# Local attention blocks of a hybrid model: score banks by row half, one bank for queries, keys and FF values, and another written order

## Chip, cores and metric

One Trainium2 chip, all eight cores, one launch. Every batch of four is computed on two cores (c and c + 4) that both do the local blocks in full. The metric is the device time in microseconds of the slowest core, median of several runs. TensorE is PE, ScalarE ACT, VectorE DVE, GpSimd POOL and SyncE SP in the profile.

## What is computed

Eight residual steps on x of shape (4, 512, 128), in float32. Two of them are the same stack of six local-attention layers, and that stack is the part that the change touches. Cut to what matters:

```python
def attn_layer(x, Wqkv, qs, ksc, Wo):              # 16 heads of 64, windows of 32
    q, k, v = split(x @ Wqkv)
    q, k = l2norm(q) * qs, l2norm(k) * ksc         # per head
    q = q * cos * scale + rotate_half(q) * sin * scale
    k = k * cos / scale + rotate_half(k) * sin / scale
    # each window of 32 queries sees the 64 keys of its own and the window before
    attn = softmax(where(mask, -max, 8 * q @ k.T), -1)
    return (attn @ v) @ Wo

def ffn_layer(x, g, bln, W1, b1, W2, b2):          # 128 -> 2 x 341 -> 128
    a, gate = split((layernorm(x) * g + bln) @ W1 + b1)
    return a * gelu(gate) @ W2 + b2

for i in range(6):                                 # shift: half of the channels move by one token
    x = attn_layer(shift_tokens(x), ...) + x
    x = ffn_layer(shift_tokens(x), ...) + x
```

The other steps are small attentions (16 heads of 8), a linear attention and two SwiGLU layers.

## The kernel before

All stages are written by hand, engine by engine, with semaphores between them. `local_block` runs twice. Its work is cut into 24 tiles: 6 layers by 4 blocks of 128 tokens (TB = 4). Each tile has two calls m = 2n and 2n + 1, one for each half of the 16 heads; a call has 8 heads. For each call the engines do this:

- TensorE `project` (queries and keys, 512 columns each, bank pair PJ), ScalarE `square`, VectorE `sum_squares`, `rotate_straight` and `rotate_crossed` (the two products of the rotation), GpSimd `guard_sums`, `add_rotated` and `scale_rows`, ScalarE `log_of_sums` and `inverse_norms` for the norms.
- TensorE `turn_queries` and `turn_keys` (four transposes each, banks TQ and TK), ScalarE `keep_queries`, VectorE `keep_keys`.
- TensorE `score` (line 521): 32 products of 64 rows by 32 queries and 64 keys, two instructions each in float32. They add to a mask that ScalarE's `set_band` has put into the bank SB ahead of it. VectorE `row_maxima`, ScalarE `exponentials` (eight calls), VectorE `denominators` and `reciprocals`, GpSimd `normalise`, VectorE `turn_weights`, TensorE `weigh_values` (bank PO).
- Once for each window of 32 tokens (four a tile) TensorE `values` (line 532), ScalarE `keep_values`. The values are already multiplied by Wo: the stage ahead of the block makes these products (wvo) and stores them.

For each tile follows the FF part: `keep_out`, `turn_out`, `add_attention`, `centre`, `ff_square`, `variance`, `ff_log`, `ff_inverse`, `normed`, `scaled`, `gate`, `value` (both from w1, the values into the key bank TK), `gelu`, `gated`, `project_out`, `add_ff`. Gelu needs another function table on ScalarE than the exponential and the logarithm, so each tile loads two tables (lines 760 and 762). A tile's projection waits for `add_ff` of the tile four before it, its own block in the layer before.

The order on each engine is a loop of 29 rounds (TILES + 5). In round r the same list of calls runs for tiles r, r - 1, r - 2, r - 3 and r - 4, each where the tile exists; the ends are thus the same list with calls missing. A `yield` ends a half round; `weave` uses them to start the calls of the next stage (guests) on the same engines: from half round 33 of the first block and 41 of the second. In the first block GpSimd clears the guest's tiles there.

The banks of the 8 in PSUM before: PJ 0 and 1, TQ 2, TK 3, SB 4, VP (values) 5, PO 6, FB (the FF part) 7.

The score before: column group 32j takes row half j % 2, all into one bank.

Of the kernel before, what the change touches and what calls it, by code (L numbers as in the profile page):

```python
# [13 lines left out]
P = 128  # L14
# [11 lines left out]
TB = SEQ // P  # L26
# [239 lines left out]
def local_block(core, attention, before=None):  # L266
# [26 lines left out]
    ROUNDS = TILES + 5  # L293
    N_STEPS = 2 * ROUNDS
    TABLE_PARTS = 3
    PJ, TQ, TK, SB, VP, PO, FB = ps[:, 0:2, :], ps[:, 2, :], ps[:, 3, :], ps[:, 4, :], ps[:, 5, :], ps[:, 6, :], ps[:, 7, :]
# [4 lines left out]

    def tile(r, lag):

        n = r - lag
        return n if 0 <= n < TILES else None
# [88 lines left out]
    def gpsimd(pool):  # L394
# [54 lines left out]
        for r in range(ROUNDS):  # L449
            if (n := tile(r, 0)) is not None:  # L450
                guard_sums(2 * n)
            if (n := tile(r, 0)) is not None:
                add_rotated(2 * n)
            if (n := tile(r, 0)) is not None:
                scale_rows(2 * n)
            if (n := tile(r, 0)) is not None:
                guard_sums(2 * n + 1)
            yield
            if (n := tile(r, 1)) is not None:
                normalise(2 * n)  # L460
            if (n := tile(r, 0)) is not None:
                add_rotated(2 * n + 1)
            layer_tables(r)
            if (n := tile(r, 1)) is not None:
                normalise(2 * n + 1)
            if (n := tile(r, 0)) is not None:
                scale_rows(2 * n + 1)
            yield

    def tensor(pe):  # L470
# [13 lines left out]
        def turn_queries(m):  # L484
            pe.wait_ge(qkr_done.sem, qkr_done.at(m + 1))
            pe.wait_ge(q_kept.sem, q_kept.at(m))
            for j in range(4):
                last = pe.transpose(TQ[:, j * P:j * P + P], qkr[:, m % 2, 0, j * P:j * P + P], core.ident[:, :])  # L488
            last.then_inc(tq_ready.sem, 1)

        def turn_keys(m):
            pe.wait_ge(qkr_done.sem, qkr_done.at(m + 1))
# [8 lines left out]
            for j in range(4):  # L501
                last = pe.transpose(TK[:, j * P:j * P + P], qkr[:, m % 2, 1, j * P:j * P + P], core.ident[:, :])  # L502
            last.then_inc(tk_ready.sem, 1)

        def score(m):
            t, up = divmod(m % (2 * TB), 2)
            if m == 0:
                pe.wait_ge(tables_done.sem, tables_done.at(OWN_TABLES))
                pe.matmul(SB.rearrange("p (i c) -> p i c", i=2), core.ident16[:, :], band[:, None, :].to_broadcast([P, 2, TB * KEYS]),
# [93 lines left out]
        for r in range(ROUNDS):  # L603
            if (n := tile(r, 4)) is not None:
                project_out(n)
# [2044 lines left out]
```

## Time and profile before

| | us |
|---|---|
| median of 3 runs (1159.53 to 1160.22) | 1160.02 |
| the profiled execution, its own time | 1161.47 |
| its span on the slowest core (1) | 1159.7 |
| spans of the eight cores | 1148.5 to 1159.7 |
| busy, of the span: PE, DVE | 1049.1, 862.8 |
| busy, of the span: ACT, POOL | 892.5, 604.8 |

How to read it: an engine's busy time is the time in which at least one of its instructions runs. Instructions of ScalarE and VectorE overlap their neighbours a little, so that the time from one start to the next, the slot, is shorter than the duration shown; the slot is what an instruction costs its engine. The local blocks run from 120 to 540 us and from 623 to 1040 us of the span. A row of the order in time ends with the idle time before it and with what ended that, in square brackets.

### The profile page before, as it was taken

What the parts mean: (1) busy time and instruction counts of PE and PEld (TensorE: products, weight loads), DVE (VectorE), ACT (ScalarE), POOL (GpSimd) and SP (SyncE); (2) the same over time, 40 slices, a digit from 0 to 9 for tenths busy, and PEclk for the clock granted to TensorE, in tenths of its full rate; (3) what the DMA queues carried; (4) which work ended last, traced back from release to release, by engine and by line L of the source; (5) the groups of instructions that cost most, each with busy time, mean ns of one, the idle gap of its engine ahead of it and who ended that gap; (6) DMA issues with size and microseconds to landing.
All of it is one profiled execution on the core that took longest, in us unless ns stands there. A gap on an engine that the chain in (4) does not pass through costs nothing. (4 is left out here: it accounts for less than half of the span.)

```text
span 1159.7 us, 35256 instructions; the slowest of 8 cores (1148.5 to 1159.7 us)
## 1 busy us (share of the span) xinstructions
PE 1049.1 (90%) x14466; PEld 624.5 (54%) x14466; DVE 862.8 (74%) x1486; ACT 892.5 (77%) x2234; POOL 604.8 (52%) x504
## 2 busy tenths in 40 slices
PE   6797699999999999996795999999999999968697
PEld 2531256666666556664452466666666665644254
DVE  5572488989989898973654789899998989844372
ACT  4575379999999889994282699999999998964354
POOL 3020387767677867651021776777777776620020
PEclk9999799999999999996796999999999999978798
DMA  6932202011112100000322011111102000000020
GB/s 179 265 148 91 91 3 75 20 39 38 57 38 64 39 20 3 3 3 1 89 93 91 2 39 39 57 38 57 39 21 75 24 11 3 3 19 21 1 60 6
DMA packets 28528, 56.97 MB, mean 49 GB/s; under 512 B 4188, under 2 KB 20554, under 8 KB 24528
## 3 DMA queue, kind: packets, MB, share of 16 engines
q1 hardware_dynamic: 27336, 47.83, 13.4%
q10 hardware_dynamic: 1032, 6.88, 1.6%
q8 instruction: 115, 1.88, 0.7%
q14 instruction: 45, 0.37, 0.1%
HBM read 46.00 MB, written 8.59 MB: 47 GB/s over the span
## 5 line engine op out<-in xcount | busy, mean ns | idle before, releaser
L416 POOL TENSOR_TENSOR ra<-ra,rb 128x1024 f32<-128x1024 f32 x96 | 226.7, 2362 | 52.2 <-DVE rb L818 52.2
L532 PE MATMUL ps<-wvo,z 128*32 128x512 f32 x1536 | 204.7, 604 | 1.4 <-ACT vs L662 1.4
L482 PE MATMUL ps<-wq,z 128*128 128x512 f32 x384 | 190.6, 620 | 13.0 <-DVE rb L818 8.6
L427 POOL TENSOR_TENSOR qkr<-ra,inv 128x1024 f32<-128x1024 f32 x96 | 182.6, 1903 | 6.7
L683 ACT ACTIVATE pr<-ps,neg 128x64 f32<-128x64 f32 x768 | 167.2, 333 | 3.2 <-DVE neg L793 0.2
L662 ACT ACTIVATE vs<-ps 128x512 f32<-128x512 f32 x192 | 116.6, 607 | 18.9 <-PE ps L532 18.4
L824 DVE TENSOR_REDUCE ssq<-sq 128x16 f32<-128x1024 f32 x96 | 116.5, 1214 | 19.7 <-ACT sq L654 19.6
L435 POOL TENSOR_TENSOR pn<-pr,rden 128x512 f32<-128x512 f32 x96 | 100.1, 1043 | 47.9 <-DVE rden L799 47.7
L810 DVE TENSOR_TENSOR ra<-ps,rope 128x1024 f32<-128x1024 f32 x96 | 116.6, 1215 | 8.4 <-ACT sq L654 8.4
L548 PEld LDWEIGHTS ps<-vs,pt 128*32 128x32 f32 x2976 | 87.4, 110 | 56.6 <-issue 53.7
L818 DVE TENSOR_TENSOR rb<-ps,rope 128x1024 f32<-128x1024 f32 x96 | 116.4, 1212 | 0.0
L654 ACT ACTIVATE sq<-ps 128x1024 f32<-128x1024 f32 x96 | 98.1, 1022 | 23.0 <-PE ps L482 22.7
L482 PEld LDWEIGHTS ps<-wq,z 128*128 128x128 f32 x384 | 69.6, 202 | 67.6 <-issue 55.8
L521 PE MATMUL ps<-kt,qt 64*32 64x64 f32 x6144 | 105.5, 218 | 0.4 <-issue 0.4
L548 PE MATMUL ps<-vs,pt 128*32 128x128 f32 x2976 | 101.8, 273 | 0.6 <-DVE pt L839 0.4
L521 PEld LDWEIGHTS ps<-kt,qt 64*32 64x32 f32 x6144 | 90.1, 107 | 20.7 <-issue 13.8
L420 POOL TENSOR_SCALAR ssq<-ssq 128x16 f32<-128x16 f32 x96 | 23.4, 244 | 148.4 <-DVE ssq L824 148.4
L793 DVE TENSOR_REDUCE neg<-ps 128x8 f32<-128x512 f32 x96 | 65.8, 685 | 38.6 <-PE ps L521 38.2
L1658 DVE TENSOR_REDUCE nm<-ps 128x1 f32<-128x512 f32 (+3 forms) x128 | 65.7, 581 | 21.7 <-PE ps L1348 21.6
L829 DVE COPY kt<-ps 128x512 f32<-128x512 f32 x96 | 65.8, 685 | 6.9 <-PE ps L502 5.6
L833 DVE TENSOR_REDUCE den<-pr 128x8 f32<-128x512 f32 x96 | 65.4, 681 | 4.2 <-ACT pr L683 2.8
L488 PE MATMUL ps<-ident,qkr 128*128 128x128 f32 x384 | 61.2, 283 | 7.2 <-POOL qkr L427 7.2
(318 smaller groups left out, 1941.7 us busy)
## 6 DMA issues: line engine op xcount, KB each, us to landing
wvo<-wvo_scratch SPq DMA_DIRECT2D x12, 1024.0 KB, 5.0
wq<-in_L_ffn_Wqkv SPq DMA_DIRECT2D x12, 1024.0 KB, 5.2
wvo_scratch<-pt ACTq DMA_DIRECT2D x6, 1024.0 KB, 6.8
w<-in_L_ffn_W SPq DMA_DIRECT2D x12, 341.0 KB
pt<-in_L_ffn_Wqkv SPq DMA_DIRECT2D x6, 512.0 KB, 8.2
pt<-in_L_ffn_Wo SPq DMA_DIRECT2D x6, 512.0 KB, 10.4
w<-in_L_ffn_W SPq DMA_DIRECT2D x12, 128.0 KB
ks<-norm_key_pieces SPq DMA_DIRECT2D x9, 96.0 KB
```

Of the source, the lines that this page charges most:

```text
L416: pool.tensor_tensor(ra[:, m % 2, :, :], ra[:, m % 2, :, :], rb[:, :, :], ALU.add).then_inc(sum_done.sem, 1)
L427: pool.tensor_tensor(qkr[:, m % 2, :, :].rearrange("p s (h c) -> p (s h) c", c=HD), ra[:, m % 2, :, :].rearrange("p s (h c) -> p (s h) c", ...
L435: pool.tensor_tensor(pn[:, m % 2, :, :], pr[:, m % 2, :, :], rden[:, m % 2, :, None].to_broadcast([P, 8, KEYS]), ALU.mult).then_inc(pn_don ...
L482: pe.matmul(PJ[:, qk, :], z[:, tile_cols(n)], wq[l % 2][:, at:at + 512], start=True, stop=True).then_inc(pj_ready.sem, 1)
L521: last = pe.matmul(SB[32 * j:32 * j + 32, at:at + KEYS], qt[rows, m % 2, (2 * i + p) * TB + w, :], kt[rows, 4 * up + 2 * i + p, t * P + w ...
L532: last = pe.matmul(VP[32 * j:32 * j + 32, :], z[:, w * WIN:w * WIN + WIN], wvo[l % 2][:, j, :], start=True, stop=True)
L548: last = pe.matmul(PO[32 * w:32 * w + 32, t * P:t * P + P], pt[:, m % 2, i * TB + w, half, :], vs[:, v, 2 * up + i, :], start=up == 0 and ...
L662: act.activation(vs[:, w, :, :].rearrange("p u c -> p (u c)"), VP, ACT.Copy).then_inc(v_kept.sem, 1)
L683: last = act.activation(pr[:, m % 2, i, :], SB[:, i * KEYS:i * KEYS + KEYS], ACT.Exp, bias=neg[:, m % 2, i:i + 1])
L810: dve.tensor_tensor(ra[:, m % 2, :, :].rearrange("p s (h c) -> p s h c", c=HD), both, table, ALU.mult)
L818: dve.tensor_tensor(rb[:, :, :].rearrange("p s (h e c) -> p s h e c", h=8, e=2), swapped, table, ALU.mult).then_inc(rope_done.sem, 1)
L824: dve.tensor_reduce(ssq[:, m % 2, :], sq[:, :, :].rearrange("p s (h c) -> p (s h) c", c=HD), AX.X, ALU.add).then_inc(ss_done.sem, 1)
```

## The change

The score writes into two banks (3 and 4, 256 columns in each): the bank is given by the row half e, and in each column group j both row halves work. Which head goes where changes with it, so wvo's order of parts (`by_parity`) changes in the stage ahead. Queries, keys and FF values share bank 2, with waits for it. The straight and the crossed rotation swap places. The table of the exponential is loaded ahead of the first call that needs it, not right after gelu. The loop covers rounds 5 to 18 with another order; rounds before and after it are written out call by call on each engine (10 and 20 half rounds, cut here). The number of half rounds, and so the guests' places, stay. No DMA changes. For the order of a round and the waits, the diff:

```diff
+    FIRST_ROUND, LAST_ROUND = 5, 19
-    PJ, TQ, TK, SB, VP, PO, FB = ps[:, 0:2, :], ps[:, 2, :], ps[:, 3, :], ps[:, 4, :], ...
+    PJ, TQ, TK, SB, VP, PO, FB = ps[:, 0:2, :], ps[:, 2, :], ps[:, 2, :], ps[:, 3:5, 0:TB * KEYS], ...
 def gpsimd(pool):
+        for r in range(FIRST_ROUND, LAST_ROUND):
+            normalise(2 * (r - 2))
+            add_rotated(2 * (r - 1) + 1)
+            scale_rows(2 * (r - 1) + 1)
+            normalise(2 * (r - 2) + 1)
             yield
+            layer_tables(r)
+            guard_sums(2 * r)
+            add_rotated(2 * r)
+            scale_rows(2 * r)
+            guard_sums(2 * r + 1)
             yield
 def tensor(pe):
         def turn_queries(m):
             pe.wait_ge(qkr_done.sem, qkr_done.at(m + 1))
-            pe.wait_ge(q_kept.sem, q_kept.at(m))
+            n, up = divmod(m, 2)
+            if up == 0:
+                if n - 1 >= 0:
+                    pe.wait_ge(k_kept.sem, k_kept.at(2 * (n - 1) + 2))
+                if 0 <= n - 3 < TILES:
+                    pe.wait_ge(fm_done.sem, fm_done.at(3 * (n - 3) + 3))
+            else:
+                pe.wait_ge(k_kept.sem, k_kept.at(2 * n + 1))
         def turn_keys(m):
             pe.wait_ge(qkr_done.sem, qkr_done.at(m + 1))
...
+            pe.wait_ge(q_kept.sem, q_kept.at(2 * n + 1))    # even m; 2 * n + 2 for odd m
         def score(m):
-            for i in range(2):
-                for w in range(TB):
-                    for j in range(4):
-                        p, e = divmod(j, 2)
+            for w in range(TB):
+                for j in range(4):
+                    p, i = divmod(j, 2)
+                    for e in range(2):
                         rows = slice(64 * e, 64 * e + 64)
-                        at = (i * TB + w) * KEYS
-                        last = pe.matmul(SB[32 * j:32 * j + 32, at:at + KEYS], qt[rows, m % 2, (2 * i + p) * TB + w, :],
-                                         kt[rows, 4 * up + 2 * i + p, ...], start=False, ...)
+                        c = 2 * (i ^ e) + p
+                        last = pe.matmul(SB[32 * j:32 * j + 32, e, w * KEYS:w * KEYS + KEYS], qt[rows, m % 2, c * TB + w, :],
+                                         kt[rows, 4 * up + c, ...], start=False, ...)
         def values(v):
+            if w % TB == 0 and v >= WINDOWS:
+                pe.wait_ge(z_ffn.sem, z_ffn.at(v // TB - TB + 1))
+        project(0, 0)
+        project(0, 1)
+        values(0)
+        values(1)
+        project(1, 0)
+        project(1, 1)
+        values(2)
+        values(3)
+        project(2, 0)
...
+        for r in range(FIRST_ROUND, LAST_ROUND):
+            score(2 * (r - 2) + 1)
+            turn_queries(2 * (r - 1))
+            project_out(r - 4)
+            values(4 * (r - 1) + 1)
+            turn_out(r - 3)
+            turn_keys(2 * (r - 1))
+            project(2 * r, 0)
+            project(2 * r, 1)
+            centre(r - 3)
+            score(2 * (r - 1))
+            values(4 * (r - 1) + 2)
             yield
+            variance(r - 3)
+            turn_queries(2 * (r - 1) + 1)
+            values(4 * (r - 1) + 3)
+            turn_keys(2 * (r - 1) + 1)
+            project(2 * r + 1, 0)
+            project(2 * r + 1, 1)
+            gate(r - 3)
+            value(r - 3)
+            weigh_values(2 * (r - 2))
+            values(4 * r)
+            weigh_values(2 * (r - 2) + 1)
             yield
 def scalar(act):
+        for r in range(FIRST_ROUND, LAST_ROUND):
+            log_of_sums(2 * (r - 1))
+            square(2 * (r - 1) + 1)
+            inverse_norms(2 * (r - 1))
+            act.preload_act_table(ACT.Gelu)
+            gelu(r - 4)
+            set_band(2 * (r - 2) + 1)
+            keep_values(4 * (r - 1))
+            act.preload_act_table_set("natural_log_exp_and_others")
+            log_of_sums(2 * (r - 1) + 1)
+            keep_queries(2 * (r - 1))
+            keep_out(r - 3)
+            exponentials(2 * (r - 2) + 1)
+            inverse_norms(2 * (r - 1) + 1)
             yield
+            set_band(2 * (r - 1))
+            keep_values(4 * (r - 1) + 1)
+            ff_square(r - 3)
+            square(2 * r)
+            keep_values(4 * (r - 1) + 2)
+            ff_log(r - 3)
+            keep_queries(2 * (r - 1) + 1)
+            ff_inverse(r - 3)
+            exponentials(2 * (r - 1))
+            scaled(r - 3)
+            keep_values(4 * (r - 1) + 3)
             yield
 def vector(dve):
         def rotate_straight(m):
-            dve.tensor_tensor(ra[:, m % 2, :, :]..., both, table, ALU.mult)
+            dve.tensor_tensor(ra[:, m % 2, :, :]..., both, table, ALU.mult).then_inc(rope_done.sem, 1)
         def rotate_crossed(m):
-            dve.tensor_tensor(rb[:, :, :]..., swapped, table, ALU.mult).then_inc(rope_done.sem, 1)
+            dve.tensor_tensor(rb[:, :, :]..., swapped, table, ALU.mult)
+        for r in range(FIRST_ROUND, LAST_ROUND):
+            reciprocals(2 * (r - 2))
+            sum_squares(2 * (r - 1) + 1)
+            rotate_crossed(2 * (r - 1) + 1)
+            gated(r - 4)
+            rotate_straight(2 * (r - 1) + 1)
+            row_maxima(2 * (r - 2) + 1)
+            add_ff(r - 4)
+            add_attention(r - 3)
+            keep_keys(2 * (r - 1))
+            denominators(2 * (r - 2) + 1)
             yield
+            reciprocals(2 * (r - 2) + 1)
+            turn_weights(2 * (r - 2))
+            row_maxima(2 * (r - 1))
+            rotate_crossed(2 * r)
+            rotate_straight(2 * r)
+            normed(r - 3)
+            sum_squares(2 * r)
+            keep_keys(2 * (r - 1) + 1)
+            turn_weights(2 * (r - 2) + 1)
+            denominators(2 * (r - 1))
             yield
 in the stage ahead (wvo's products):
+    by_parity = lambda a: a.rearrange("p v (up e c) -> p e (v up) c", e=2, c=P)
-                    act.activation(wvo[l][:, 2:4, :], ps[:, 3:5, :], ACT.Copy)
+                    act.activation(by_parity(wvo[l][:, 2:4, :]), ps[:, 3:5, :].rearrange("p e (u c) -> p e u c", c=P), ACT.Copy)
```

The exponentials, the maxima and the band copy read or write the same elements in the two banks, by as many instructions of the same size as before; the first band goes in with two products of 256 columns instead of one of 512. The old loops with their `tile(r, lag)` conditions go.

## Rows read from the trace of the kernel before

**Rows 1.** Windows, one round: length; busy us of PE, PEld, DVE, ACT, POOL; clock; DMA.

```profile
748.27:764.36 16.09, 16.09 (x276) 10.20 (x273) 14.56 (x25) 15.26 (x42) 11.64 (x10) 1.00 0.01 4
```

**Rows 2.** TensorE in time order, second block: start us, us, what, count.

```profile
760.62 1.10 PE L521 MATMUL ps<-kt,qt 64*32 64x64 f32 x64
761.65 0.66 PE L488 MATMUL ps<-ident,qkr 128*128 128x128 f32 x4
762.14 0.83 PE L588 MATMUL ps<-fm,w 128*128 128x128 f32 x6
...
763.35 1.06 PE L532 MATMUL ps<-wvo,z 128*32 128x512 f32 x8
764.34 0.33 PE L556 MATMUL ps<-ident,zt 128*128 128x128 f32 x1
...
767.99 1.06 PE L532 MATMUL ps<-wvo,z 128*32 128x512 f32 x8
768.87 1.06 PE L548 MATMUL ps<-vs,pt 128*32 128x128 f32 x32
...
776.71 1.10 PE L521 MATMUL ps<-kt,qt 64*32 64x64 f32 x64
```

**Rows 3.** Waits from 725 to 870 us: total us, times, longest.

```profile
ACT fq L704 <- PE ps L566: 2.3, 9, 0.3
```

**Rows 4.** Windows of 20 ns, score instructions alone (x: those in flight).

```profile
776.74:776.76 0.02, 0.02 (x4) 0.02 (x8) 1.00 0.00 0
...
776.80:776.82 0.02, 0.02 (x8) 0.02 (x12) 1.00 0.00 0
...
776.86:776.88 0.02, 0.02 (x12) 0.02 (x9) 1.00 0.00 0
```

**Rows 5.** Groups by shape, 725 to 870 us: count, busy us, mean ns.

```profile
L521 PE MATMUL ps<-kt,qt 64*32 64x64 f32 x1152 | 19.8, 218 | 0.0
...
L521 PEld LDWEIGHTS ps<-kt,qt 64*32 64x32 f32 x1152 | 16.9, 107 | 2.9 <-issue 1.8
...
L482 PEld LDWEIGHTS ps<-wq,z 128*128 128x128 f32 x72 | 12.6, 195 | 8.6 <-issue 8.6
```

**Rows 6.** ScalarE in time order, second block.

```profile
758.62 1.28 ACT L760 ACT_TABLE_LOAD   x1
759.92 0.87 ACT L723 ACTIVATE gl<-ps,ffc 128x128 f32<-128x128 f32 x3
760.81 1.28 ACT L762 ACT_TABLE_LOAD   x1
```

**Rows 7.** VectorE in time order, first block, from gated on.

```profile
405.67 0.86 DVE L856 SCALAR_TENSOR_TENSOR fm<-ps,ffc,gl 128x128 f32<-128x128 f32 x3 [0.39 <-ACT gl L723]
406.45 1.21 DVE L818 TENSOR_TENSOR rb<-ps,rope 128x1024 f32<-128x1024 f32 x1
407.58 0.68 DVE L793 TENSOR_REDUCE neg<-ps 128x8 f32<-128x512 f32 x1
408.18 0.71 DVE L862 SCALAR_TENSOR_TENSOR z<-ps,ffc,za 64x128 f32<-64x128 f32 x2
```

**Rows 8.** Windows, start and drain of the first block.

```profile
120.00:198.20 78.20, 69.20 (x985) 38.34 (x986) 58.81 (x84) 53.38 (x143) 51.56 (x39) 0.89 0.09 33
...
507.50:540.20 32.70, 24.19 (x369) 17.13 (x365) 14.77 (x39) 23.52 (x59) 5.94 (x5) 0.88 0.01 2
...
135.00:140.00 5.00, 4.41 (x17) 1.59 (x21) 1.13 (x2) 0.59 (x1) 4.24 (x2) 0.50 0.00 0
```

**Rows 9.** First waits of VectorE, then of TensorE, in the first block.

```profile
124.77 1.23 DVE L810 TENSOR_TENSOR ra<-ps,rope 128x1024 f32<-128x1024 f32 x1 [4.69 <-ACT sq L654]
...
127.18 3.78 PE L482 MATMUL ps<-wq,z 128*128 128x512 f32 x4 [3.65 <-DVE rb L818]
```

**Rows 10.** A guest's memset on GpSimd, then TensorE's wait.

```profile
389.56 3.51 POOL L1208 MEMSET ks<- 128x4096 f32 x1
...
399.46 0.66 PE L502 MATMUL ps<-ident,qkr 128*128 128x128 f32 x4 [1.93 <-POOL qkr L427]
```

More of the change, by code:

```diff
@@ new lines, in tensor @@
+        turn_queries(5)
+        variance(0)
+        values(11)
+        turn_keys(5)
+        yield
+        project(7, 0)
+        project(7, 1)
+        gate(0)
+        value(0)
+        weigh_values(2)
+        values(12)
+        weigh_values(3)
+        yield
+        score(5)
+        turn_queries(6)
+        project_out(0)
+        values(13)
+        turn_keys(6)
+        turn_out(1)
+        project(8, 0)
+        project(8, 1)
+        yield
+        score(6)
+        turn_queries(7)
@@ new lines, in tensor @@
+        score(35)
+        turn_queries(36)
+        project_out(15)
+        values(73)
+        turn_keys(36)
+        turn_out(16)
+        project(38, 0)
+        project(38, 1)
+        yield
+        centre(16)
+        score(36)
+        variance(16)
+        values(74)
+        weigh_values(34)
+        values(75)
+        turn_queries(37)
+        yield
+        project(39, 0)
+        project(39, 1)
+        turn_keys(37)
+        weigh_values(35)
+        gate(16)
+        value(16)
@@ new lines, in tensor @@
+        values(76)
+        yield
+        score(37)
+        project_out(16)
+        turn_queries(38)
+        values(77)
+        turn_out(17)
+        turn_keys(38)
+        project(40, 0)
+        project(40, 1)
+        yield
+        score(38)
+        centre(17)
+        turn_queries(39)
+        weigh_values(36)
+        values(78)
+        variance(17)
+        turn_keys(39)
+        yield
+        project(41, 0)
+        project(41, 1)
+        weigh_values(37)
+        gate(17)
+        value(17)
@@ new lines, in tensor @@
+        value(18)
+        values(84)
+        weigh_values(39)
+        yield
+        score(41)
+        turn_queries(42)
+        project_out(18)
+        values(85)
+        turn_out(19)
+        project(44, 0)
+        project(44, 1)
+        turn_keys(42)
+        yield
+        centre(19)
+        values(86)
+        score(42)
+        turn_queries(43)
+        variance(19)
+        values(87)
+        turn_keys(43)
+        yield
+        project(45, 0)
+        project(45, 1)
+        values(88)
@@ new lines, in tensor @@
+        weigh_values(40)
+        gate(19)
+        value(19)
+        values(89)
+        yield
+        weigh_values(41)
+        score(43)
+        turn_queries(44)
+        project_out(19)
+        values(90)
+        turn_keys(44)
+        project(46, 0)
+        project(46, 1)
+        yield
+        turn_out(20)
+        score(44)
+        values(91)
+        turn_queries(45)
+        centre(20)
+        values(92)
+        variance(20)
+        yield
+        turn_keys(45)
+        project(47, 0)
@@ new lines, in tensor @@
+        project(47, 1)
+        values(93)
+        score(45)
+        gate(20)
+        value(20)
+        yield
+        weigh_values(42)
+        weigh_values(43)
+        project_out(20)
+        turn_queries(46)
+        turn_out(21)
+        values(94)
+        centre(21)
+        yield
+        turn_keys(46)
+        variance(21)
+        score(46)
+        turn_queries(47)
+        values(95)
+        turn_keys(47)
+        gate(21)
+        yield
+        weigh_values(44)
+        value(21)
```

911 lines of the change are left out of this document (737 added, 174 removed).

## The prediction

> **What bounds the kernel now.** I went from the busy time in 40 slices to the windows of one round each, then to the order of time on TensorE, and last to the ends of the local blocks. The reader is to see this. In a steady round TensorE is busy for all of its 16.09 us, ScalarE for 15.26, VectorE for 14.56, GpSimd for 11.64 [rows 1]. The same score call comes back 16.09 us later [rows 2]. So the round lasts as long as TensorE's calls in a row, and ScalarE has 0.8 us less to do: that is all that a shorter TensorE queue can win. ScalarE's small waits are for TensorE: the FF logarithm waits 2.3 us in nine rounds, 0.25 each [rows 3]. The ends are another matter. In the first 78.2 us of a block TensorE is busy for 69.2, part of it at half clock (0.50 in the window from 135 to 140), VectorE for 58.8 and ScalarE for 53.4 [rows 8]; TensorE waits 3.65 us for the second projection's rotation [rows 9]. In the last 32.7 us ScalarE is busy for 23.5 [rows 8].
>
> **The score, the one edit that shortens an engine's work.** One call is 64 instructions (1152 in 18 calls, [rows 5]) and takes 1.03 us to the start of the next work [rows 2]. Before, column groups 0 and 2 use the upper row half and 1 and 3 the lower, so four tiles of the array work, all into one bank. After, both halves work in each column group, each half into its own bank, so eight tiles work. In slices of 20 ns the instructions in flight at the start of a call go from 4 to 8 to 12 in steps of 0.06 us [rows 4]: four tiles start one instruction each every 0.06 us. Eight tiles would need 8 x 0.06 = 0.48 us for 64, the lower bound. What else could set the pace is the issue of instructions and loads. At 776.80 twelve loads are in flight [rows 4], each lasts 107 ns [rows 5] and the call began at 776.71, so a load starts at least every 10 ns: 0.64 us for 64. The call also has a start and an end of its own, some 0.1. So the slot is between 0.48 and 0.75 us if tiles set the pace, and 1.03 if they don't. I take 0.65, near the rate seen for loads: 0.38 less a call, 0.76 less a round.
>
> The Trainium skill ("TensorE: Matmul & The Clock Gate", the section on the wait of 56 ns) says that matmuls never start closer than about 25 ns however small. By that a call would need 64 x 25 = 1.6 us and no arrangement of tiles could help; the trace disagrees, since the call takes 1.03 us, 16 ns an instruction. What it would bring, a call that doesn't shorten, is rival 1 below.
>
> **What the new order costs TensorE.** Four-column work followed by full-width work holds the queue 0.99 us (values before the output transpose), followed by its own kind 0.88 [rows 2]: a change of tile shape costs about 0.1 us. The old round has nine such changes, the new one ten (score, queries, values, turn_out and on, score, values, variance, values, keys and on, weigh and values): +0.10. TensorE then needs 16.09 - 0.76 + 0.10 = 15.43 us.
>
> **ScalarE.** The two table loads of 1.28 us a round stay [rows 6]. Putting the exponential's table behind a band copy and a value copy moves a load, not its length, and both copies already run behind a load without another one: priced at nothing. All other calls are the same in number and shape, the band copy and the maxima over two banks too (512 columns as before; bounds -0.05 and +0.1 each, I take 0). So its floor stays 15.26. With TensorE at 15.43 and ScalarE at 15.26, each waiting for the other several times a round, I allow 0.07 of waits: a round of 15.5, 0.59 less. VectorE's 14.56 and GpSimd's 11.64 are still covered; if ScalarE were faster, VectorE's would be next.
>
> **Waits that are added.** Queries, keys and FF values now share bank 2. So turn_queries waits for the key copy of the call before and, for an even call, for gated; turn_keys waits for the query copy. Behind turn_queries on TensorE stand project_out, values, turn_out, turn_keys and both projections; for them wait VectorE (rotations) and ScalarE (square). Bank 2 in one round: four sets of transposes of 0.5 [rows 2], four copies of 512 columns at about 0.7 (the maxima's 0.68 over as many), value 0.8 and gated 0.86 [rows 7], 6.5 us and under 8 with hand-overs, of 15.5. The bank isn't full; only its place in the order can hurt. After gelu, gated (0.78 to the next start), the straight rotation (1.13, as the crossed one takes now), the maxima (0.6) and add_ff (0.71) [rows 7] must pass before turn_out, 3.3 us with hand-overs, while TensorE has score, queries, project_out and values to do, 0.65 + 0.5 + 0.8 + 1.0 = 2.95 [rows 2]. TensorE must therefore trail ScalarE a little; priced at nothing in the round, bound 0.4. The rotation order swap releases the bank of the projections after the same two instructions: nothing. values waits for z_ffn once a tile, satisfied a round earlier. The parity order of wvo in the stage ahead writes the same bytes by the same number of instructions: nothing, bound 0.2 us a layer's copy.
>
> **The ends.** At full pace TensorE runs from 198.2 (tile 5's projection) to 507.5, 309.3 us or 19.2 rounds; 19.2 x 0.59 = 11.4 us a block. The start: values run in the gaps, so that TensorE has work while the first rotations run, and its clock comes up earlier. The 78.2 us can't go under VectorE's 58.8 plus the 4.7 until the first square [rows 9], 63.5, and needn't exceed 78.2; I take 70, about half of the room: 8 less. The drain: 32.7 us with 23.5 of ScalarE; the last tile's chain of table loads and FF calls remains. I take 3 less (bounds 0 and 6). The guest's memset of 3.51 us on GpSimd makes TensorE wait 1.93 us for scaled rows [rows 10]; a shorter round leaves GpSimd 0.6 us less slack, so +0.6 once.
>
> **Sum.** A block: -11.4 - 8 - 3 = -22.4. Two blocks and the guest: -44.8 + 0.6 = -44.2. The profiled execution took 1161.5 us (span 1159.7): 1117.3. The median of the runs is 1.5 lower: 1116 us.
>
> **Rivals.**
> 1. The score doesn't shorten, as loads set its pace. A load of 128 columns takes 195 ns and one of 32 takes 107 [rows 5], 0.92 ns a column, so 29 ns for 32 columns; if the loads of one row half follow one another, 64 x 29 / 2 = 0.93 us, close to the call's 1.03. Against it: twelve in flight at once with a length that doesn't grow. Then each round is 0.1 longer: +1.9 - 11 = -9.1 a block, 1142 us. The same page of the Trainium skill, section on LDWEIGHTS, gives columns / 1.2 ns, 27 ns for 32; by it the call would take 0.85 us of loads. Chance 0.15.
> 2. The score shortens, but the waits around the shared bank and add_ff give most back: with the bound of 0.4 a round is 15.9. -0.19 x 19.2 - 11 = -14.6 a block: 1131 us. For it: two engines within 0.2 us of each other. Against: bank 2 is half empty. Chance 0.13.
> 3. Slower: turn_queries of the even call stands behind gated, gated behind gelu, gelu behind a table load (1.28 + 0.87 + 0.86 = 3.0 us, [rows 6, 7]), all of them now ahead of TensorE's projections. If TensorE stops there 1.0 us a round on top of rival 1, 38.4 x 1.0 - 18 = +20: 1180 us. It decides from 0.5 us a round on. Against: gelu stands early in ScalarE's round, and only with an unshortened score does this reach the wrong side. Chance 0.10.
>
> **Numbers.** My forecast, a score slot between 0.5 and 0.8 and rounds up to 15.7, has 0.62 and spans about 1100 to 1129. The range 1098 to 1148 takes in most of it and of rivals 1 and 2, some 0.8. About 0.2% is what a measurement can tell from no change here; rivals 1 and 2 are far on the faster side. Faster 0.87, within 0.2% 0.03, slower 0.10.
>
> **What would show it.** A score call's slot near 0.65 us and its instructions in flight rising by eight, not four; a round of 15.5 us in the windows with ScalarE at 15.2 or more busy; the table loads still 1.28 each; tile 5's projection some 70 us after the first; last add_ff some 398 us after the first projection, not 420. I'm wrong if the slot stays 1.03, if TensorE's idle before turn_queries or turn_out passes 0.4 us a round, or if the ends keep their length.

## The result: 20 us less, not 44

The changed kernel takes 1139.24 us (median of 4 runs, 1137.54 to 1143.87); the kernel before took 1159.78 us beside it (1159.23 to 1160.22). The ratio is 0.983 [0.980, 0.986]. A second session of the same file gave 0.983 [0.980, 0.987] (experiment 9). So the direction and the range held, and the size was less than half of what was forecast. All comparisons here leave out runs in which the cores of one die or of both had a lower clock.

The head of the page after, with the score's group and its two big neighbours, and the score's group before:

```profile
span 1142.1 us, 35385 instructions; the slowest of 8 cores (1127.6 to 1142.1 us)
...
PE 1032.6 (90%) x14468; PEld 597.8 (52%) x14468; DVE 861.4 (75%) x1486; ACT 873.4 (76%) x2234; POOL 606.2 (53%) x504
...
L639 PE MATMUL ps<-wvo,z 128*32 128x512 f32 x1536 | 208.5, 607 | 4.7 <-ACT vs L999 4.4
...
L583 PE MATMUL ps<-wq,z 128*128 128x512 f32 x384 | 185.3, 605 | 7.5 <-issue 4.1
...
L626 PE MATMUL ps<-kt,qt 64*32 64x64 f32 x6144 | 82.7, 224 | 4.3 <-ACT ps L1027 2.3
```

```profile
L521 PE MATMUL ps<-kt,qt 64*32 64x64 f32 x6144 | 105.5, 218 | 0.4 <-issue 0.4
```

TensorE is busy for 16.5 us less in all. The score's products are as many as before (6144), and their group fell from 105.5 to 82.7 us busy. The profiled run took 1143.87 us, the longest of its four, and the profile before was of a run of 1161.47.

One round of the first block in time order on TensorE (start, length, line, what, count), answering to [rows 2]:

```profile
299.62 0.86 PE L626 MATMUL ps<-kt,qt 64*32 64x64 f32 x64
300.41 0.66 PE L596 MATMUL ps<-ident,qkr 128*128 128x128 f32 x4
...
305.30 0.86 PE L626 MATMUL ps<-kt,qt 64*32 64x64 f32 x64
...
315.31 0.86 PE L626 MATMUL ps<-kt,qt 64*32 64x64 f32 x64
```

The slot of a score call is 300.41 - 299.62 = 0.79 us; it was 1.03. The round is 315.31 - 299.62 = 15.69 us; it was 16.09. TensorE has no gap in this round and one of 0.20 us in the next, as their windows say (length; busy us of PE, PEld, DVE, ACT, POOL; clock; DMA), answering to [rows 1]:

```profile
299.62:315.31 15.69, 15.69 (x275) 9.71 (x271) 14.57 (x25) 14.70 (x41) 10.96 (x9) 1.00 0.24 84
315.31:331.00 15.69, 15.49 (x271) 9.68 (x271) 14.29 (x24) 14.44 (x40) 11.93 (x9) 1.00 0.01 2
```

ScalarE, forecast to stay at 15.26 and to be nearly the bound, is at 14.4 to 14.7. Its calls have their old lengths; it is the new order that does it, since the same order with the old score has 14.69 (experiment 5). In time order the calls overlap better; first two of them before, on core 1, then the changed kernel:

```profile
756.48 0.28 ACT L672 ACTIVATE inv<-ssq 128x16 f32<-128x16 f32 x1
756.79 0.31 ACT L676 ACTIVATE inv<-inv,small 128x16 f32<-128x16 f32 x1
```

```profile
310.70 0.65 ACT L999 ACTIVATE vs<-ps 128x512 f32<-128x512 f32 x1
311.18 0.28 ACT L1009 ACTIVATE inv<-ssq 128x16 f32<-128x16 f32 x1
311.35 1.02 ACT L991 ACTIVATE sq<-ps 128x1024 f32<-128x1024 f32 x1
312.27 0.30 ACT L1013 ACTIVATE inv<-inv,small 128x16 f32<-128x16 f32 x1
312.58 1.28 ACT L1167 ACT_TABLE_LOAD   x1
313.88 0.88 ACT L1060 ACTIVATE gl<-ps,ffc 128x128 f32<-128x128 f32 x3
314.65 0.60 ACT L1027 ACTIVATE ps<-bandf 128x512 f32<-128x512 f32 x1
```

Gelu costs 0.77 to the next start, where the table load behind it made that 0.89 [rows 6]; and a square now stands between log_of_sums and inverse_norms, so that log_of_sums costs 0.17 to the next start, where it was 0.31. These two make some 0.26 of the 0.56 us that ScalarE is busy less in this round; what makes the rest I didn't follow. TensorE alone is the bound; ScalarE, the next one (14.57 on the mean of the two windows, as much as VectorE in the first), is about a microsecond behind.

The start of a block, windows of the changed kernel (first row: from its first projection to tile 5's, answering to the first of [rows 8]):

```profile
121.41:191.84 70.43, 66.44 (x1001) 33.95 (x1002) 58.02 (x83) 53.64 (x145) 49.52 (x36) 0.98 0.16 51
...
126.40:131.40 5.00, 4.04 (x20) 0.99 (x20) 2.99 (x4) 2.42 (x6) 2.68 (x3) 1.00 0.00 1
131.40:136.40 5.00, 4.26 (x23) 1.28 (x24) 2.99 (x4) 2.03 (x5) 4.35 (x3) 1.00 0.00 0
```

This is 70.4 us with 66.4 of TensorE and a clock of 0.98, where it was 78.2 (78.0 from the first projection itself) with 69.2 and 0.89 [rows 8]. TensorE idles 4.0 us instead of 9.0, and its clock is at the upper level (2.4 GHz) from 126.4 on, with values calls between the projections; before it was 0.50, the lower level (1.2 GHz), in the window from 135 to 140.

**Where the time went.** Each block cut at the starts of its first projection, of turn_out for tiles 0, 16 and 23, and at the end of the last add_ff, on the slowest core of each profile (us; worked out from the order in time):

```
                        start   0 to 16  16 to 23   end    block
before, block 1         45.65   261.21   102.85    10.27   419.98
before, block 2         44.49   257.59   104.27    10.65   417.00
after,  block 1         38.07   256.18   102.54    10.98   407.77
after,  block 2         39.17   252.16   106.55    10.99   408.87
loop_drain, block 1     37.39   254.55   104.14    10.59   406.67
loop_drain, block 2     37.40   251.40   104.59    10.13   403.52
```

The blocks give 12.2 and 8.1 us, against 22.4 forecast for each. The time outside the blocks is 2.7 us longer on these cores (over the eight cores it is 311.4 to 322.7 us before and 314.2 to 325.4 after, so this is no more than cores differ), and 20.3 - 2.7 is the difference of the two spans, 1159.7 - 1142.1. The start gave 7.6 and 5.3; the sixteen rounds 5.0 and 5.4, where 16 x 0.40 is 6.4; the drain and the end nothing in block 1 and minus 2.6 in block 2. The last two rows are of an experiment below.

### The profile page after: what moved, and what is told of

Same layout as the page of the kernel before. It is cut to its first block, busy times and chain, and to the rows that moved or that the text cites. A ratio compares the mean times of both kernels' runs of the same rounds, so it can differ in the third digit from the quotient of the medians.

```text
span 1142.1 us, 35385 instructions; the slowest of 8 cores (1127.6 to 1142.1 us)
## 1 busy us (share of the span) xinstructions
PE 1032.6 (90%) x14468; PEld 597.8 (52%) x14468; DVE 861.4 (75%) x1486; ACT 873.4 (76%) x2234; POOL 606.2 (53%) x504
## 4 chain that ended last, share of the span: by engine, by line
PE 51%; DVE 6%; ACT 4%; issue 2%; DMA 2%; POOL 1%; SPq 0%; DVEq 0%; ACTq 0%; POOLq 0%
PE ps L639 10%; PE ps L583 9%; PE ps L655 5%; PE ps L626 4%; PE ps L607 3%; PE ps L596 3%; PE ps L695 2%; PE ps L682 2%; PE ps L689 2%; PE ps L673 1%; PE ps L669 1%; DMA qs<-latent_query_pieces 1%; PE ps L663 1%; PE ps L3301 1%; PE ps L2747 1%
## 5 line engine op out<-in xcount | busy, mean ns | idle before, releaser
L639 PE MATMUL ps<-wvo,z 128*32 128x512 f32 x1536 | 208.5, 607 | 4.7 <-ACT vs L999 4.4
L583 PE MATMUL ps<-wq,z 128*128 128x512 f32 x384 | 185.3, 605 | 7.5 <-issue 4.1
L1404 DVE TENSOR_TENSOR rb<-ps,rope 128x1024 f32<-128x1024 f32 x96 | 116.7, 1215 | 17.5 <-ACT sq L991 17.4
L655 PE MATMUL ps<-vs,pt 128*32 128x128 f32 x2976 | 105.6, 275 | 0.6 <-DVE pt L1425 0.6
L655 PEld LDWEIGHTS ps<-vs,pt 128*32 128x32 f32 x2976 | 83.2, 110 | 34.0 <-issue 31.2
L583 PEld LDWEIGHTS ps<-wq,z 128*128 128x128 f32 x384 | 66.1, 192 | 64.7 <-issue 52.1
L626 PE MATMUL ps<-kt,qt 64*32 64x64 f32 x6144 | 82.7, 224 | 4.3 <-ACT ps L1027 2.3
L626 PEld LDWEIGHTS ps<-kt,qt 64*32 64x32 f32 x6144 | 66.9, 105 | 32.3 <-ACT ps L1027 15.5
L1378 DVE TENSOR_REDUCE neg<-ps 128x8 f32<-128x512 f32 x96 | 65.7, 684 | 18.2 <-PE ps L626 18.1
L1425 DVE STREAM_TRANSPOSE pt<-pn 128x512 f32<-128x512 f32 x96 | 66.0, 693 | 2.4 <-POOL pn L430 2.2
```

The lines of the kernel that those rows point to most:

```text
L583: pe.matmul(PJ[:, qk, :], z[:, tile_cols(n)], wq[l % 2][:, at:at + 512], start=True, stop=True).then_inc(pj_ready.sem, 1)
L626: last = pe.matmul(SB[32 * j:32 * j + 32, e, w * KEYS:w * KEYS + KEYS], qt[rows, m % 2, c * TB + w, :], kt[rows, 4 * up + c, t * P + w * W ...
L639: last = pe.matmul(VP[32 * j:32 * j + 32, :], z[:, w * WIN:w * WIN + WIN], wvo[l % 2][:, j, :], start=True, stop=True)
L655: last = pe.matmul(PO[32 * w:32 * w + 32, t * P:t * P + P], pt[:, m % 2, i * TB + w, half, :], vs[:, v, 2 * up + i, :], start=up == 0 and ...
L1404: dve.tensor_tensor(rb[:, :, :].rearrange("p s (h e c) -> p s h e c", h=8, e=2), swapped, table, ALU.mult)
```

## The experiments

Each expectation names its own theories (T1 and T2 for short).

**1. One row half after the other.** Same banks, same order of the round; only the order of the 32 products in a call differs, so that the products of one row half, on four tiles, stand ahead of those of the other.

```diff
-            for w in range(TB):
-                for j in range(4):
-                    p, i = divmod(j, 2)
-                    for e in range(2):
+            for e in range(2):
+                for w in range(TB):
+                    for j in range(4):
+                        p, i = divmod(j, 2)
```

> The changed kernel, but each score call does all products of the upper row half first and then all of the lower, so that four tiles of the array work at a time instead of eight. Theory 1 (the whole gain of the round comes from eight tiles at once): the call's slot goes back from 0.79 us to 1.03, the round from 15.69 to 16.2, the time from 1139 to about 1155 us or slower than the changed kernel by some 16 us. Theory 2 (the gain comes from the new order, the score is shorter for another reason, such as the new order of operands): slot 0.8, time unchanged.

Measured: 1148.7 and 1149.5 us, ratio 0.990 [0.988, 0.992]. In time order:

```profile
704.77 0.99 PE L626 MATMUL ps<-kt,qt 64*32 64x64 f32 x64
705.70 0.66 PE L596 MATMUL ps<-ident,qkr 128*128 128x128 f32 x4
```

The slot is 0.93, not 1.03, and the time some 9 us longer than the changed kernel's. The theory had the sign and missed the size, as the edit doesn't hold the call to four tiles. Slices of 20 ns of this call (x behind the busy time of PE: products in flight), and below them the fullest of the call before [rows 4]:

```profile
704.96:704.98 0.02, 0.02 (x15) 0.02 (x10) 1.00 0.00 0
...
705.22:705.24 0.02, 0.02 (x27) 0.02 (x12) 1.00 0.00 0
```

```profile
777.24:777.26 0.02, 0.02 (x18) 0.02 (x11) 1.00 0.00 0
```

For its first 0.25 us the call has no more in flight than the call before had at the same places (15 at 0.2 us in both), though this half has a bank of its own: a bank of its own alone doesn't quicken it. Then 27 are in flight, where four tiles held 18 at most before, so products of the other half must be running beside those of the first. I read the 0.10 between 0.93 and 1.03 as this overlap. The 0.14 that is left to 0.79 is then the least that eight tiles from the start are worth, not all of it; no run holds the call to four tiles with two banks.

**2. One row half inside a window.** Again only the order of the products: within each window the upper half's four, then the lower's.

```diff
-                for j in range(4):
-                    p, i = divmod(j, 2)
-                    for e in range(2):
+                for e in range(2):
+                    for j in range(4):
+                        p, i = divmod(j, 2)
```

> The changed kernel with another order inside a score call: for each window the four column groups of the upper row half, then the four of the lower, instead of upper and lower in turn. Still eight tiles. Theory 1 (the supply of instructions sets the pace, after those that stood ready): slot 0.79 us as now, time within 2 us of the changed kernel. Theory 2 (loads or products of neighbouring tiles hold each other up, by their order): the slot moves by 0.05 us or more, the time by 4 us or more.

Measured: 1138.87 us, 0.981 [0.980, 0.983], slot 0.79. A new order of the eight tiles changes nothing, so it isn't neighbouring tiles that hold each other up. What holds the call up is seen in slices of 20 ns of one call of the changed kernel (x behind the busy time of PE: products in flight, then that of PEld: loads in flight), answering to [rows 4]:

```profile
315.32:315.34 0.02, 0.02 (x5) 0.02 (x6) 1.00 0.00 0
315.34:315.36 0.02, 0.02 (x8) 0.02 (x12) 1.00 0.00 0
...
315.44:315.46 0.02, 0.02 (x18) 0.02 (x21) 1.00 0.00 0
...
315.54:315.56 0.02, 0.02 (x32) 0.02 (x10) 1.00 0.00 0
...
315.62:315.64 0.02, 0.02 (x24) 0.02 (x2) 1.00 0.00 0
...
315.70:315.72 0.02, 0.02 (x17) 0.02 (x9) 1.00 0.00 0
```

Eight products start at once, as forecast. Up to 315.54 thirty-two products are in flight: they began within 0.23 us, some 7 ns apart on average, which is the pace of the prediction's lower bound (eight each 0.06 us, 0.24 for 32). Then the loads fall from 21 to 2 while products still run: the next loads come late, and the remaining 32 pairs go at a slower pace, (0.79 - 0.23) / 32 = 17 ns each with this pause and the call's end in it. The array has room there, so the pairs arrive too slowly.

The Trainium skill ("TensorE: Matmul & The Clock Gate", the section on the array as 16 blocks of 32x32) gives TensorE's queue a depth of 64 instructions. That would be 32 pairs of load and product, and the trace agrees with the place of the dip; that it is this queue running empty is my reading.

**3. Each product twice.** Leaves the number of calls, doubles the products: the scores are twice theirs, so the weights aren't the reference's.

```diff
-                for j in range(4):
+                for j in (0, 1, 2, 3, 0, 1, 2, 3):
```

> The changed kernel with each score product issued twice, 128 instructions a call instead of 64 (the scores are then not those of the reference). It gives the pace of the second 64 without a call's start and end. Theory 1 (after the first 32 pairs, which stood ready, TensorE's instruction supply sets the pace, 11 ns or more a load and product): slot 0.79 + 0.70 or more = 1.5 us. Theory 2 (the tiles set the pace, eight in 0.06 us, as the prediction's lower bound had it): 0.79 + 0.48 = 1.27 us. Theory 3 (loads of one row half follow one another, 29 ns each): 0.79 + 0.93 = 1.72 us.

Measured: 1247.98 us in one run. In time order:

```profile
704.86 1.48 PE L626 MATMUL ps<-kt,qt 64*32 64x64 f32 x128
706.27 1.06 PE L639 MATMUL ps<-wvo,z 128*32 128x512 f32 x8
...
715.60 0.74 PE L626 MATMUL ps<-kt,qt 64*32 64x64 f32 x51
717.53 1.01 PE L626 MATMUL ps<-kt,qt 64*32 64x64 f32 x77 [1.19 <-issue]
```

An undisturbed call takes 1.41, 0.62 more for 64 more pairs: 9.7 ns a pair, between the first two theories (0.70 and 0.48 more); 0.93 more, as the third had it, is far off. The deep dip is there once, after the first 32. So a call of 64 is 0.79 = 64 x 0.0097 plus 0.17 of its own; this splits what was measured and explains nothing by itself. And something new: TensorE stops for 1.2 us in the middle of a call and waits for nothing that the profile shows. The list of waits has this for the whole run (us, times, longest):

```profile
PE ps L626 <- issue: 34.0, 27, 2.2
```

**4. Half of the keys.** Only the first 32 of the 64 keys are multiplied; the other columns hold the mask alone. Half of the streamed columns, the same number of instructions.

```diff
-                        last = pe.matmul(SB[..., w * KEYS:w * KEYS + KEYS], qt[...], kt[..., t * P + w * WIN:t * P + w * WIN + KEYS], ...)
+                        last = pe.matmul(SB[..., w * KEYS:w * KEYS + WIN], qt[...], kt[..., t * P + w * WIN:t * P + w * WIN + WIN], ...)
```

> The changed kernel with each score product over the first 32 of its 64 keys (the other 32 columns keep the mask only): as many instructions and loads, half the columns. Theory 1 (the supply of instructions sets the pace): slot 0.75 to 0.79 us. Theory 2 (the tiles of the array do): the part that scales with columns halves, slot 0.79 - 0.24 = 0.55 us or less.

Measured: 1127.34 us in one run. A call in time order and in slices of 40 ns (two views of core 0):

```profile
707.27 0.76 PE L626 MATMUL ps<-kt,qt 64*32 64x32 f32 x64
707.95 1.06 PE L639 MATMUL ps<-wvo,z 128*32 128x512 f32 x8
```

```profile
701.74:701.78 0.04, 0.04 (x28) 0.04 (x31) 1.00 0.00 0
701.78:701.82 0.04, 0.04 (x32) 0.04 (x24) 1.00 0.00 0
...
701.90:701.94 0.04, 0.04 (x25) 0.04 (x3) 1.00 0.00 0
```

The slot is 0.69 in most calls (0.68 in this one): half of the columns are worth 0.10 of 0.79, so all of them some 0.2 (an estimate, if it goes on in a straight line). That is between the theories and nearer to T1. The dip in the loads (31 to 3) stays. The number of instructions, which this edit keeps, carries most of the call.

**5. The new order with the old score.** Banks, score and wvo's parts as before; the round's order, the added waits, the written ends and the place of the table load as after.

```diff
-    PJ, TQ, TK, SB, ... = ps[:, 0:2, :], ps[:, 2, :], ps[:, 2, :], ps[:, 3:5, 0:TB * KEYS], ...
+    PJ, TQ, TK, SB, ... = ps[:, 0:2, :], ps[:, 2, :], ps[:, 3, :], ps[:, 4, :], ...
```

> The new order on every engine, but the score of before in its one bank 4, queries and keys in banks 2 and 3 (the added waits stay), and wvo's old order of parts. Theory 1 (the new order saves nothing in a round, since TensorE is full; the score alone does): slot 1.03 us, round 14.11 + 2.06 = 16.2 us, 0.1 more than before; with the start's gain of 6 us a block the time is about 1155 us. Theory 2 (the order itself shortens a round): below 16.0, time 1140 to 1148 us.

Measured: 1159.41 us, 0.999 [0.997, 1.000]. The slot is 1.03 again and the round 16.17. With the score taken off, 16.17 - 2.06 = 14.11, and the changed kernel has 15.69 - 1.58 = 14.11 too; the kernel before has 14.03. So the order costs 0.08 a round (forecast: 0.10). The start gives 6 us a block, and the longer rounds and the drain (tiles 16 to 23 take 106.2 and 107.3 us on core 2, before 103.0 and 104.0 on the same core) take it back. The order alone is worth nothing; it is the shorter score that pays.

**6. The new banks in the old order.** The score of after and the shared bank, in the loop of before, with the waits that the sharing needs there.

```diff
 def value(n):
+            pe.wait_ge(q_kept.sem, q_kept.at(min(2 * (n + 2) + 2, STEPS)))
```

> The score in two banks and the shared bank 2, but the order of before on every engine, with its loops, its ends and its places of the tables. TensorE's calls would need 16.09 - 0.48 = 15.6 us a round. Theory 1 (the old order cannot use it: the FF values must now wait until ScalarE has copied the queries out of bank 2, which is 0.6 us later in the trace of before than the place of the values): round between 16.1 and 16.5, time 1155 to 1172 us. Theory 2 (the banks alone give the gain of the round): round 15.6, time about 1141 us.

Measured: 1197.51 us, 1.033 [1.030, 1.036], far above both theories. In time order, core 5:

```profile
311.90 0.83 PE L581 MATMUL ps<-fh,w 128*128 128x128 f32 x6
313.32 0.90 PE L589 MATMUL ps<-fh,w 128*128 128x128 f32 x6 [0.59 <-ACT qt L673]
```

The slot is 0.79 here too, and yet the round is 16.73. `value` starts 1.42 us after `gate`, where it took 0.67 before: it waits for the query copy out of the bank that it writes, and ScalarE has its table loads and gelu around that time. The keys' transposes, which wait for a query copy too, start 0.94 us after project_out, where it was 0.67. The two make 1.0 of the 1.1 us between this round and the one that the score alone would give. So it is the sharing that costs in the old order, and the new banks need the new order. The sharing is nearly free in the new order. In the old one a round that the score alone would bring to 16.09 - 0.48 = 15.61 lasts 16.73, and the kernel is 37 us slower than the one before.

**7. The exponential's table right behind gelu.** The changed kernel with that one line back in its old place, at every gelu.

```diff
             gelu(r - 4)
+            act.preload_act_table_set("natural_log_exp_and_others")
             set_band(2 * (r - 2) + 1)
             keep_values(4 * (r - 1))
-            act.preload_act_table_set("natural_log_exp_and_others")
             log_of_sums(2 * (r - 1) + 1)
```

> The changed kernel with the exponential's table loaded right behind each gelu, as before. Theory 1 (only a load's place moves, 1.28 us either way): within 2 us of the changed kernel. Theory 2 (the band copy ahead of the load lets the odd score call start 1.3 us earlier, and that call is near the bound): the score waits for its band, the round grows from 15.69 by up to 1 us, the time by up to 30 us.

Measured: ratio 1.029 [1.021, 1.037], 1181.9 us in the profiled run. ScalarE in time order, TensorE in time order, and TensorE's list of waits, all on the slowest core:

```profile
699.78 0.87 ACT L1060 ACTIVATE gl<-ps,ffc 128x128 f32<-128x128 f32 x3
700.67 1.28 ACT L1169 ACT_TABLE_LOAD   x1
701.97 0.60 ACT L1027 ACTIVATE ps<-bandf 128x512 f32<-128x512 f32 x1
```

```profile
700.23 1.06 PE L655 MATMUL ps<-vs,pt 128*32 128x128 f32 x32
702.62 0.86 PE L626 MATMUL ps<-kt,qt 64*32 64x64 f32 x64 [1.34 <-ACT ps L1027]
```

```profile
PE ps L626 <- ACT ps L1027: 47.6, 36, 2.7
```

The band copy stands behind the load, 1.28 us later, and the score of the odd call waits 1.34 us for it in a full round, 36 times in all: the round is 17.09 instead of 15.69, more than the theory allowed. This line is worth 4.6% of the time by the ratios (some 40 us by the profiled runs), more than the whole change. The step that priced it at nothing was wrong: it asked whether a copy can stand behind a load, and not who waits for that copy.

**8. The loop's order at both ends.** The written start and drain replaced by the list of the loop, calls without a tile left out. The beginning of TensorE's part:

```diff
         project(0, 0)
         project(0, 1)
-        values(0)
-        values(1)
+        yield
         project(1, 0)
         project(1, 1)
-        values(2)
-        values(3)
-        project(2, 0)
-        project(2, 1)
+        values(0)
         yield
...
```

> The changed kernel without the written-out ends: the loop's own list of calls runs for all rounds, with calls of tiles that do not exist left out. Theory 1 (the written start gains 6 us a block over the loop, the written drain gains nothing, since it takes 19.3 us from tile 19's output transpose to tile 20's where the loop takes 15.7): start 6 us later, drain 0 to 6 us shorter, time between 1139 and 1151 us. Theory 2 (both ends gain, and without them the drain is longer by some 5 us a block too): 1155 us or more.

Measured: 1146.32 us, 0.987 [0.985, 0.990]. The start is longer by 4.7 us in block 1 and 2.6 in block 2 on core 5 (42.8 and 41.8), the drain is no worse (103.6 and 104.4 from tile 16 to 23, the last part 1.4 shorter). TensorE waits 3.65 us for the second projection's rotation as before, and its granted clock is 0.66 and 0.70 in the two windows of 5 us from 125.63 on, where the written start has 1.00 from 126.4.

**9. The written start, the loop's order from there on.** An edit of the drain alone; some of TensorE's part:

```diff
-        turn_keys(36)
         turn_out(16)
+        turn_keys(36)
         project(38, 0)
         project(38, 1)
-        yield
         centre(16)
         score(36)
-        variance(16)
         values(74)
-        weigh_values(34)
-        values(75)
-        turn_queries(37)
         yield
+        variance(16)
+        turn_queries(37)
+        values(75)
+        turn_keys(37)
...
```

> The changed kernel with its written start and its loop, but the loop's own list of calls to the end in place of the 20 written half rounds. From the runs so far: the written drain takes 102.4 us from tile 16's output transpose to tile 23's in the first block and 106.5 in the second, the loop's 103.7 in both, and what comes after is 1.4 shorter. Theory 1 (the written drain gives nothing in the first block and costs 3 to 4 us in the second, where the next stage's calls run beside it): 1134 to 1137 us. Theory 2 (the written start only pays with the written drain): 1139 us or more.

Measured: 1134.68 us, 0.978 [0.976, 0.980]. It beats both kernels. Then it ran again, and so did the changed kernel itself beside it on one chip:

> The version with the written start and the loop's drain once more, beside the changed kernel. Theory 1 (the written drain costs about 4 us, most of it in the second block): 3 to 6 us under the changed kernel in the same call. Theory 2 (the difference seen was between chips): the same within 1.5 us.

> The changed kernel itself, on the same chip as the next one, so that the two can be told apart: ratio to before 0.983 as before, 1137 to 1141 us.

Measured: 0.979 [0.977, 0.981] and 0.983 [0.980, 0.987], with runs of 1135.6 to 1138.3 us for the one and 1137.8 to 1139.4, once 1149.5, for the other. The intervals overlap a little; both times the loop's drain came out ahead, by 4 to 6 us the first time (the changed kernel's time being of another session) and by 2 (medians) to 5 (ratios) the second. The reason shows in the second block of the changed kernel (core 2), in a written round:

```profile
907.02 0.60 PE L607 MATMUL ps<-ident,qkr 128*128 128x128 f32 x4
908.23 1.08 PE L655 MATMUL ps<-vs,pt 128*32 128x128 f32 x32 [0.61 <-DVE pt L1425]
...
911.76 0.86 PE L626 MATMUL ps<-kt,qt 64*32 64x64 f32 x64
913.19 0.93 PE L695 MATMUL ps<-fm,w 128*128 128x128 f32 x6 [0.57 <-DVE fm L1442]
```

TensorE comes to the weights and to gated's output too early. This round lasts 17.0 us and the next 17.4 (18.5 on core 5), where the loop's list has 15.69 for both and 16.6 for the one in which the guests begin. In block 1 the written drain is 1.6 us shorter from tile 16 to 23, in block 2 it is 2.0 longer (the table above). Counted from tile 15's output transpose, where the two orders part, to the end of the block, and on the median of eight cores, the written drain takes 0.2 us less in block 1 and 3.0 more in block 2. The changed kernel as it stands gives away some 3 us there.

## Why the prediction was right in direction and wrong in size

- **The bound.** TensorE's calls in a row made the round before and make it after; that held. The score's slot was the right lever: without it the change is worth nothing (experiment 5), and without the new order it costs 37 us (experiment 6).
- **The slot of the score** is one of the two terms that failed: 0.65 forecast, 0.79 measured. The lower bound 0.48 took the tiles' pace, and the 0.65 took the rate of loads at the very start of a call, at least one each 10 ns, with 0.1 of start and end left out of it. The rate held (9.7 ns a pair in experiment 3), and the call's own share is 0.17, not under 0.1. Within a call the pace isn't even: the first 32 products came at the tiles' pace, and then the loads ran short (experiment 2). What was wrong is that a pace seen at the start of a call was taken for all of its 64. Two calls a round: 0.28 of the missing gain.
- **Transitions, waits.** 0.10 forecast, 0.08 measured. The 0.07 allowed for waits between TensorE and ScalarE didn't come, as ScalarE fell to 14.7 and not 15.26. So the round is 15.69 = 14.03 + 0.08 + 1.58, against 15.5.
- **Rounds at full pace.** 0.40 x 19.2 = 7.7 us a block instead of 11.4.
- **The start.** 70 forecast for the stretch to tile 5's projection, 70.4 measured, with the cause as given: values in the gaps, the clock up earlier. The size was taken as half of the room, so that it agrees so closely is luck. Experiment 8 shows that the written order makes 2.6 to 4.7 us of it; the loop's own list makes the rest. In block 2 it gave 5.3 to the first turn_out, not 8.
- **The drain** is the other term that failed, and the larger. 3 us less forecast for each block, with bounds of 0 and 6. From tile 16 on, block 1 lost 0.4 us and block 2 lost 2.6, though these stretches hold some 5 full rounds too, which are shorter. The step failed by taking for granted that an order written out for the drain is better than the list, and by looking only at the last 32.7 us, while the loss lies in the rounds before them (experiment 9). And that is not all: the loop's list doesn't gain there either. From tile 16 to the end of the block it takes 114.7 us in both blocks, the kernel before 113.1 and 114.9 (the table). Its full rounds are 0.4 shorter, but the last two output transposes are 12.1 and 11.6 us apart, where they were 9.0. The forecast had no term for what the new order costs once tiles run out, and I didn't trace which wait makes it.
- **The guest.** Priced at 0.6 for GpSimd's memset. In block 1 its two rounds last 17.3 and 16.4 us, before 18.1 and 17.9: they gained. In block 2 the rounds around the guests' start are part of the drain's loss.
- **The shared bank.** "Priced at nothing in the round" is right for this order: TensorE has no gap. The bound of 0.4 belongs to this order as well; in the old one the cost is 1.1 a round (experiment 6).
- **The table.** "Moves a load, not its length", priced at nothing: the sum came out right for a wrong reason. In this order the line decides 1.40 us a round (experiment 7). Rival 3 had a mechanism of this kind, a table load ahead of what TensorE needs next; it put it at gated, and it is the band.
- **The rivals.** Rival 1's time, 1142, is the nearest to 1139, and by chance: it had the round at 16.19 and the slot at 1.03. Its thought, that loads and not tiles set the pace, is half of what happens. Rival 2's waits didn't come.

The forecast had the span 44.2 us shorter, the two profiled runs have it 17.6. The 26.6 between them, by the table, whose forecast counts 5.2 full rounds from tile 16 on: 7.3 for the slot and its round (19.2 x 0.19 in two blocks); 13.2 from tile 16 on (6.1 less forecast for each, 0.4 and 2.6 more measured, and 2.0 of this counted under the slot); 3.1 at the start of the blocks (7.6 and 5.3, not 8); 0.9 in rounds that aren't regular; 2.1 outside the blocks. The 0.9 has the stop of this core in it, which made one round 1.35 longer (below); the 2.1 is within what cores differ by.

## What to carry to other kernels

When many small products get twice the tiles, price the call by the arrival of load and product pairs, found from a long call, and not by the tiles that are free alone: here twice the tiles in the call brought 1.03 us down to 0.79, and not to half. Move a table load only after asking which engine waits for the calls on either side of it, since one line was worth more than all the rest. A drain written by hand should be timed against the loop's own list with the missing calls left out, round by round, because the ends with guests in them are where it lost; and the order of a full round should be priced at the end too, where its calls go missing.

## What the runs showed of the hardware that I hadn't expected

**A burst, then a slower pace.** The first 32 pairs of load and product start some 7 ns apart (5 ns with half of the columns), then the loads in flight fall to 2 or 3; this in two kernels with different work for each pair (experiments 2 and 4). Further pairs cost 9.7 ns each (experiment 3).

**Stops in the middle of a call.** One in the profile of the changed kernel, core 5, in time order:

```profile
235.53 0.74 PE L626 MATMUL ps<-kt,qt 64*32 64x64 f32 x50
237.39 0.34 PE L626 MATMUL ps<-kt,qt 64*32 64x64 f32 x14 [1.13 <-issue]
```

TensorE stops after 50 of 64 products, waits for no semaphore, and the round is 17.04 instead of 15.69. With twice the products there were 27 such waits, 34.0 us in all, on one core (experiment 3). In the changed kernel the stops of half a microsecond or more all fall on this same call, after the same product: on cores 3, 5 and 7 in one profile (0.9, 1.1 and 1.7 us), on cores 3, 5 and 6 in the next. They don't make the spread of its runs: core 7, with the longest stop, has a span of 1133.6 us, and core 5, with 1142.1, is long outside the blocks.

The Trainium skill ("Runtime: NRT & Kernel Launch", the section on instruction fetch) says that each engine's instructions are fetched by DMA in blocks ahead of use, mostly hidden. The trace agrees on the blocks and shows one beside each stop. Here is the row of the instruction queue from 234.8 to 234.9 on core 5:

```profile
q8 instruction: 1, 0.02, 89.6%
```

This packet of 16 KB starts 2.6 us before TensorE goes on at 237.39. In experiment 3 the eight cores have 187 such stops of half a microsecond or more in the score, and every one ends between 2.1 and 3.0 us after a packet of this queue starts; a moment taken at random has a packet at that distance in 16% of cases. The queue is TensorE's: experiment 3 adds 12288 loads and products and 48 packets (115 to 163), 256 instructions each. So a stop is, as far as traces can tell, TensorE waiting for its next instructions, which faster calls use up sooner. That is a match of times and not an experiment: no run changed how instructions come.

**Still open.** Why the loads run short after 32 pairs, what a call held to four tiles with two banks would cost (experiment 1), and why the stops fall on one core and not on another.
